# Four graph layers in one kernel: a software-pipelined loop becomes one written-out list per engine

## The edit

Each engine now runs one written-out list for all 32 groups, without a loop. In TensorE's list the digits behind a name are the PSUM banks that the piece takes: six banks rotate among all pieces, and before a piece writes a bank it waits for that bank's last readers. The two expert layers each have an output bank of their own. The residual stream lives in nine slots and is updated in place; small tiles have two to four buffers. Attention transposes the raw rows of x: the mean is taken out by a centred weight matrix, and 1/std is multiplied onto the projected values and scores. For the expert layers ScalarE normalises features 1 to 127 and feature 0 is set to one; since normalised features sum to zero, the weights are shifted by their row 0, and row 0 then holds the bias. The low half of a tile is taken from PSUM by VectorE, and the second expert layer has no `relu1` any more. `three` multiplies with both weight halves before it waits for the low data. Weights are loaded in nine parts that are waited for separately.

```diff
-PE_ORDER = [
-    (2, "f0_down5"), (4, "f1_up0"), (2, "f0_down6"), (2, "f0_down7"), (3, "g1_flip_probs"),
...
+PE_ORDER = """
+s_score:0 af:1 s_centre:2 s_rt0:3 ap:45 s_w1_f0_0:0 s_w1_f0_1:1 af:2 ap:30 af:2 s_rt1:1 s_w1_f1_0:2 s_w1_f1_1:1
+ar:4 as:5 ar:2 as:0 aq:3 am:4 ap:15 af:2 aq:0 ar:3 am:4 ap:01 as:5 af:2 pf:3 aq:4 ar:5 pr:0 am:1 as:2 ap:43 af:5
+pf:0 pt:2 pr:1 u0:2 u1:0 u2:3 aq:4 ar:1 am:2 u3:0 pt:4 ap:53 af:1 d0 u4:4 d1 u5:0 d2 d3 u6:2 u7:3 pf:5 d4 d5
...
-        def run(eng, order, pieces, setup=(), after=0):
-            with eng.Fori(DEPTH + 1, GROUPS) as t:
-                step(t, True)
...
+        def run(order, pieces):
+            seen = {}
+            for name in order.split():
+                name, _, where = name.partition(":")
+                g = seen.get(name, 0)
+                seen[name] = g + 1
+                if where:
+                    pieces[name](g, *[int(b) for b in where])
+                else:
+                    pieces[name](g)
...
+            def take(b, *use):
+                for signal, count in held[b]:
+                    pe.wait_ge(signal, count)
+                bank_of[use] = banks[b]
+                return banks[b]
+            def until(b, *readers):
+                held[b] = readers
...
-                M(bank[:, :], hi[w][:, cols], x_hi[:, :], start=start, stop=False)
-                M(bank[:, :], hi[w][:, cols], x_lo[:, :], start=False, stop=False)
-                return M(bank[:, :], lo[w][:, cols], x_hi[:, :], start=False, stop=stop)
+            def three(bank, w, cols, x_hi, x_lo, lo_ready, start, stop):
+                M(bank[:, :], hi[w][:, cols], x_hi[:, :], start=start, stop=False)
+                M(bank[:, :], lo[w][:, cols], x_hi[:, :], start=False, stop=False)
+                pe.wait_ge(*lo_ready)
+                return M(bank[:, :], hi[w][:, cols], x_lo[:, :], start=False, stop=stop)
...
+            def f1_gate(e):
+                def piece(g, b):
+                    bank = take(b, "g", e, g)
...
+                    pe.wait_ge(p1["spread_ready"], g + 1)
+                    M(bank[:, :], pick16[:, e, :], turn(p1["spread"], g)[:, :], start=True, stop=True)\
+                        .then_inc(f1["gate_done"], 1)
+                    until(b, (f1["gated_ready"], nth(g, e, E1)))
...
+            def p_apply(k):
...
+                        last = S.activation(q["normed"][:, b, 1:D], x_of(g)[:, b, 1:D], ACT.Identity,
+                                            scale=turn(q["rstd"], g)[:, b:b + 1],
+                                            bias=turn(q["shift"], g)[:, b:b + 1])
...
-                    V.tensor_tensor(f1["lo1"][e % 2][:, :], f1["relu1"][e % 2][:, :],
-                                    f1["hi1"][e % 2][:, :].bitcast(F32), ALU.subtract)\
...
+            def f1_low(e):
...
+                    V.scalar_tensor_tensor(turn(f1["lo1"], n)[:, :], bank_of["v", e, g][:, :], 0.0,
+                                           turn(f1["hi1"], n)[:, :].bitcast(F32), ALU.max,
+                                           ALU.subtract).then_inc(f1["lo1_ready"], 1)
...
+            def p_low(k, p):
...
+                    V.tensor_tensor(turn(p["lo"], g)[:, :], bank_of[k, "flip", g][:, :],
+                                    turn(p["hi"], g)[:, :].bitcast(F32), ALU.subtract).then_inc(p["lo_ready"], 1)
...
+            def g1_values(g):
...
+                    last = V.scalar_tensor_tensor(per_graph(turn(q["values"], g), b), src,
+                                                  turn(norm["b"]["rstd"], g)[:, b:b + 1], bias_g1[:, :],
+                                                  ALU.mult, ALU.add)
...
+            def g0_add(g):
...
+                V.tensor_tensor(flat(x_of(g)), flat(x_of(g)), flat(mixed_relu), ALU.add)\
+                    .then_inc(gnn["a"]["x_ready"], 1)
```

More of the change, by code:

```diff
@@ L99, in sb, with sbs @@
             return ctx.enter_context(nc.sbuf_tensor(name, shape, dt))
+        def sbs(name, count, shape, dt=F32):
+            return [sb(f"{name}_{i}", shape, dt) for i in range(count)]
         def sem(name):
             return ctx.enter_context(nc.semaphore(name))
[L105 to L118, removed]
+        banks = [ctx.enter_context(nc.psum_tensor(f"bank{i}", [P, T], F32)) for i in range(6)]
+        f0_out = ctx.enter_context(nc.psum_tensor("f0_out", [P, T], F32))
+        f1_out = ctx.enter_context(nc.psum_tensor("f1_out", [P, T], F32))
         ident = sb("ident", [P, P])
         ident16 = sb("ident16", [P, P], BF16)
+        centre = sb("centre", [P, P])
+        shift = sb("shift", [P, P])
         ones16 = sb("ones16", [KR, P], BF16)
         minus_half = sb("minus_half", [P, GB])
+        minus_one = sb("minus_one", [P, GB])
         eps_sb = sb("eps_sb", [P, GB])
@@ L132, in four_layer_kernel @@
         rt0 = sb("rt0", [P, E0])
-        rt0_b = sb("rt0_b", [P, E0])
+        rt2 = sb("rt2", [P, E1])
+        b2_f1 = sb("b2_f1", [P, E1])
+        w_g = sb("w_g", [P, 2, SC])
+        mask16 = sb("mask16", [P, CH * P], BF16)
+        w3_full = sb("w3_full", [P, H1])
+        hi = {n: sb(f"{n}_hi", [P, c], F32R) for n, c in (
+            ("w1_f0", CH * P), ("w2_f0", CH * P), ("rt1", P), ("w1_f1", H1), ("w2_f1", H1))}
+        lo = {n: sb(f"{n}_lo", [P, c], F32R) for n, c in (
+            ("w1_f0", CH * P), ("w2_f0", CH * P), ("rt1", P), ("w1_f1", H1), ("w2_f1", H1))}
@@ new lines, in four_layer_kernel @@
+        bias16 = {n: sb(f"{n}_16", [P, D], BF16) for n in ("b2_f0", "b3_f1")}
+        w_turned = sb("w_turned", [P, 2, D])
+        a_raw = sb("a_raw", [P, 2, 2])
+        w_raw = sb("w_raw", [P, 2, SC])
+        rt0_raw = sb("rt0_raw", [P, E0])
+        rt0_row = sb("rt0_row", [1, E0])
+        b1_row = sb("b1_row", [1, CH * P])
+        w1_f0_raw = sb("w1_f0_raw", [P, CH * P])
+        w1_f1_raw = sb("w1_f1_raw", [P, H1])
+        rt1_raw = sb("rt1_raw", [P, P])
+        w2_raw = {"w2_f0": sb("w2_f0_raw", [P, CH * P]), "w2_f1": sb("w2_f1_raw", [P, H1])}
@@ L151, in four_layer_kernel @@
[L151 to L165, removed]
+        b1_first = sb("b1_first", [P, E1 + 1, P])
+        pick_f32 = sb("pick_f32", [P, E1, P])
+        bias_raw = {n: sb(f"{n}_raw", [P, D]) for n in ("b2_f0", "b3_f1")}
+        bias_part = {n: sb(f"{n}_part", [P, D], BF16) for n in ("b2_f0", "b3_f1")}
+        xs = sbs("x", X_SLOTS, [P, GB, D])
         norm = {}
-        for k, src in (("g0", x0), ("p0", x1), ("g1", x2), ("p1", x3)):
+        for k in ("a", "p", "b", "q"):
@@ L171, in four_layer_kernel @@
             norm[k] = dict(
[L172 to L176, removed]
+                stats=sbs(f"{k}_stats", 2, [P, GB, 6]), mean_var=sbs(f"{k}_mean_var", 2, [P, GB, 2]),
@@ new lines, in four_layer_kernel @@
+                var_eps=sbs(f"{k}_var_eps", 2, [P, GB]), rstd=sbs(f"{k}_rstd", 2, [P, GB]),
+                **{s: sem(f"{k}_{s}") for s in ("stats_done", "var_ready", "eps_added", "rstd_ready", "flipped")})
+        for k in ("p", "q"):
+            norm[k].update(
+                minus_mean=sbs(f"{k}_minus_mean", 2, [P, GB]), shift=sbs(f"{k}_shift", 2, [P, GB]),
+                normed=sb(f"{k}_normed", [P, GB, D]),
+                **{s: sem(f"{k}_{s}") for s in ("mean_turned", "shift_ready", "normed_ready")})
@@ L220, in four_layer_kernel @@
-        p1 = dict(
-            full=sb("p1_full", [P, T]), hi=sb("p1_hi", [P, T], F32R), lo=sb("p1_lo", [P, T], F32R),
-            hidden=sb("p1_hidden", [P, T]),
-            t6={s: sb(f"p1_{s}", [P, GB, E1]) for s in (
-                "logits", "shifted", "exps", "ranked", "first", "others", "at_second", "ranked2", "second",
-                "gate1", "gate2", "gates", "rest1")},
-            t1={s: sb(f"p1_{s}", [P, GB]) for s in (
+            full=sb("p_full", [P, T]), hi=sbs("p_hi", 2, [P, T], F32R), lo=sbs("p_lo", 2, [P, T], F32R),
@@ new lines, in four_layer_kernel @@
+            top=sb("p_top", [P, GB]), at_top=sb("p_at_top", [P, GB, E0]), ranked=sb("p_ranked", [P, GB, E0]),
+            first=sb("p_first", [P, GB]), onehot=sb("p_onehot", [P, GB, REP, E0], BF16),
+            spread=sbs("p_spread", 2, [P, T], BF16),
+            link=sem("p_link"), LINKS=4,
+            **{s: sem(f"p_{s}") for s in ("full_ready", "hi_ready", "lo_ready", "logits_done", "onehot_ready",
+                                          "spread_flipped", "spread_ready")})
+        p1 = dict(
+            hi=sbs("q_hi", 2, [P, T], F32R), lo=sbs("q_lo", 2, [P, T], F32R),
+            hidden=sb("q_hidden", [P, T]),
+            t6={s: sb(f"q_{s}", [P, GB, E1]) for s in (
+                "shifted", "exps", "ranked", "first", "others", "at_second", "ranked2", "second",
+                "gate1", "gate2", "gates", "rest")},
+            t1={s: sb(f"q_{s}", [P, GB]) for s in (
@@ L234, in four_layer_kernel @@
+            spread=sbs("q_spread", 2, [P, T], BF16),
+            link=sem("q_link"), LINKS=20,
+            **{s: sem(f"q_{s}") for s in (
```

(246 more changed lines are left out.)

1533 lines of the change are left out of this document (804 added, 729 removed), and 35 rows, old and new, of tables (ACT_ORDER, DVE_ORDER, PE_ORDER).

## The computation

```python
x = x + relu(gat(layernorm(x), adj, W0, a0))          # attention, layer 0
x = x + ffn0(layernorm(x))                            # 32 experts of width 32, the best one per node
x = x + gat(layernorm(x), adj, W1, a1) + bias         # attention, layer 1
x = x + ffn1(layernorm(x))                            # 6 experts, three products each, best two per node

def gat(h, adj, W, a):
    Wh = h @ W
    e = leaky_relu((Wh @ a[:128])[:, :, None] + (Wh @ a[128:])[:, None, :], 0.2)
    return softmax(where(adj > 0, e, NEG)) @ Wh
def ffn0(x):
    e = argmax(x @ router.T + router_b)
    return relu(relu(x @ W1[e] + b1[e]) @ W2[e] + b2[e])
def ffn1(x):
    w, e = top_k(softmax(relu(x @ r1 + rb1) @ r2 + rb2), 2)
    h = relu(relu(x @ w1 + b1) @ w2 + b2)             # for all 6 experts
    return sum over the 2 of softmax(w) * (h @ w3 + b3)
```

## Baseline

| What | Before |
|---|---|
| Median of three runs | 1517.84 us |
| Profiled execution, own time | 1516.46 us |
| Its span in the trace | 1514.4 us |
| TensorE (PE) busy | 1346.3 us, 89% of the span |
| VectorE (DVE) busy | 1246.0 us, 82% |
| ScalarE (ACT) busy | 936.5 us, 62% |
| GpSimd (POOL) busy | 648.5 us, 43% |
| Low half in the first expert layer, VectorE from PSUM | 681 ns each |
| Low half in the second, VectorE from two SBUF tiles | 1102 ns each |
| Chain that ended last | PE 63%, DVE 21%, issue 9%, ACT 3% |

### Its profile

The page is one execution under the profiler, slowest core; times in us unless marked ns, Lnnn a source line. Parts: engine busy times, 40 slices in busy tenths (PEclk is TensorE's granted clock), DMA queues, the critical chain, the costliest instruction groups (busy, mean ns, idle before and its releaser), DMA issues.

```text
span 1514.4 us, 27655 instructions
## 1 busy us (share of the span) xinstructions
PE 1346.3 (89%) x6820; PEld 954.6 (63%) x6820; DVE 1246.0 (82%) x3782; ACT 936.5 (62%) x2113; POOL 648.5 (43%) x977
## 2 busy tenths in 40 slices
PE   2588999999999999999999999999999999999876
PEld 1456666667666666666666666666666766666543
DVE  5568888888888888888888889888888988887653
ACT  1245666666666766666666666667666666666544
POOL 3445444445444444544444454444444443443120
PEclk9989999999999999999999999999999999999999
DMA  3100000000000000000000000000000000000000
GB/s 114 35 22 22 28 22 22 18 23 28 28 28 21 28 14 21 28 28 28 21 28 14 21 28 28 28 21 28 14 21 28 28 28 21 28 14 8 15 8 14
DMA packets 72399, 37.71 MB, mean 25 GB/s; under 512 B 3889, under 2 KB 71601, under 8 KB 72369
## 3 DMA queue, kind: packets, MB, share of 16 engines
q1 hardware_dynamic: 71360, 37.04, 8.2%
q10 hardware_dynamic: 1008, 0.33, 0.1%
HBM read 28.97 MB, written 8.39 MB: 25 GB/s over the span
## 4 chain that ended last, share of the span: by engine, by line
PE 63%; DVE 21%; issue 9%; ACT 3%; POOL 1%; DVEq 1%; SPq 1%; DMA 0%; ACTq 0%; POOLq 0%
PE out_bank L1354 8%; PE hid_bank L1091 7%; PE hid_bank L1093 7%; PE hid_bank L1092 7%; DVE f_lo L1022 6%; PE out_bank L1091 4%; PE out_bank L1093 4%; PE out_bank L1092 4%; DVE f_gated L1035 4%; PE hid_bank L1292 3%; PE value_bank L1187 3%; PE gate_bank L1341 2%; DVE g_scores L846 2%; PE value_bank L1233 2%; DVE x L885 2%
## 5 line engine op out<-in xcount | busy, mean ns | idle before, releaser
L693 ACT ACTIVATE f_relu<-hid_bank,b_f 128x512 f32<-128x512 f32 x192 | 132.3, 689 | 219.0 <-PE hid_bank L1093 218.9
L1091 PE MATMUL hid_bank<-p_hi,w_f_hi 128*128 128x512 f32 x448 | 230.6, 515 | 1.4 <-ACT p_spread L646 1.4
L655 ACT ACTIVATE f_hi<-hid_bank 128x512 fp32r<-128x512 f32 x256 | 153.3, 599 | 121.5 <-PE hid_bank L1093 93.8
L1035 DVE TENSOR_TENSOR f_gated<-f_relu,gate_bank 128x512 f32<-128x512 f32 x192 | 130.8, 681 | 118.5 <-PE out_bank L1354 107.7
L1022 DVE TENSOR_TENSOR f_lo<-f_relu,f_hi 128x512 fp32r<-128x512 f32 x192 | 211.5, 1102 | 10.1 <-ACT f_hi L682 9.6
L1354 PE MATMUL out_bank<-f_gated,w_full 128*128 128x512 f32 x384 | 193.7, 600 | 0.6 <-DVE f_gated L1035 0.6
L519 POOL TENSOR_TENSOR p_lo<-p_full,p_hi 128x512 fp32r<-128x512 f32 x64 | 81.9, 1280 | 243.6 <-ACT p_full L613 243.6
L1006 DVE SCALAR_TENSOR_TENSOR f_lo<-hid_bank,f_hi 128x512 fp32r<-128x512 f32 x256 | 171.9, 681 | 8.9 <-ACT f_hi L655 5.6
L1093 PE MATMUL hid_bank<-p_hi,w_f_lo 128*128 128x512 f32 x448 | 178.9, 399 | 0.0
L1092 PE MATMUL hid_bank<-p_lo,w_f_hi 128*128 128x512 f32 x448 | 177.8, 397 | 0.0
L671 ACT ACTIVATE f_relu<-hid_bank,b_f 128x512 f32<-128x512 f32 x192 | 132.3, 689 | 2.3 <-PE hid_bank L1093 1.7
(11 more groups left out here) (155 smaller groups left out, 3334.6 us busy)
## 6 DMA issues: line engine op xcount, KB each, us to landing
g_adj<-in_adj SPq DMA_DIRECT2D x64, 256.0 KB, 3.1
x<-in_x SPq DMA_DIRECT2D x32, 256.0 KB, 2.9
out_x<-x SPq DMA_DIRECT2D x32, 256.0 KB, 2.3
w_f_raw<-in_f_w SPq DMA_DIRECT2D x2, 512.0 KB, 6.0
w_f_raw<-in_f_w SPq DMA_DIRECT2D x2, 384.0 KB, 6.9
b_f_raw<-in_f_b SPq DMA_DIRECT2D x1, 512.0 KB, 3.4
pick_f<-in_gate_pick SPq DMA_DIRECT2D x1, 384.0 KB, 4.2
w_full<-in_f_w SPq DMA_DIRECT2D x1, 384.0 KB, 4.8
```

The source lines that it names most:

```text
L655: nc.scalar.activation(f0["hi"][c % 3][:, :], f0_bank[c][:, :], ACT.Relu)\
L693: nc.scalar.activation(f1["relu2"][e % 2][:, :], f1_mid_bank[e][:, :], ACT.Relu, bias=b2_f1[:, e:e + 1])\
L1035: V.tensor_tensor(f1["gated"][e % 2][:, :], f1["relu2"][e % 2][:, :], gate_bank[:, :], ALU.mult).then_inc(f1["gated_ready"], 1)
L1091: M(bank[:, :], hi[w][:, cols], x_hi[:, :], start=start, stop=False)
```

## Timing with the edit

The kernel now needs 9.6% less time.

The kernel takes 1373.68 us (median of four runs, 1368.25 to 1374.28) against 1518.16 us before: a ratio of 0.9042, 95% interval 0.9018 to 0.9066. The forecast was 1412 us, between 1360 and 1465.

What follows compares the result with a forecast made beforehand. TensorE was taken to bound the kernel, with mainly its 168 idle us to win. 1518 - 55 (middle) - 18 (start) - 11 (end) - 20 (triples) = 1414, say 1412 us, between 1360 and 1465.

Steps and rivals of the forecast that it cites:

- Two waits on VectorE in the middle, 80 us, of which 55 would go: TensorE, middle 1240 us: gate matmul's wait (52.3 us) and second expert product's (27.4) shrink; 25 of 80 us idle kept.
- The triple (three matmuls with split weights and data) asks for the low half later: TensorE's matmul triples: the low half is awaited only ahead of the third matmul, helping cut the middle's idle time.
- The low half is cheaper because it comes from PSUM, 81 us off VectorE: VectorE, second expert layer: reading PSUM, not two SBUF tiles, takes 681 ns against 1102, some 81 us lighter.
- The rest of VectorE about even: VectorE loses two normalising passes and gains two low halves, an add and the value scaling: about even.
- GpSimd keeps only small work: GpSimd throughout the kernel: only small work stays there; the prediction gave this no time of its own.
- 18 us at the start, 11 at the end: TensorE idle: 18 of 58 us go at the start by later groups' attention, 11 of 31 at the end by interleaving.
- The first matmul of a triple hides 52 us of waiting, 20 would return: TensorE, 448 triples: first matmul 515 ns against 399 for the third, 52 us waiting counted busy; earlier start returns 20.
- The way to the other side: New wait inside 928 triples opens 0.15 us idle TensorE each, 139 us against 104 saved: about 1550 us; chance slower 0.07.

## Afterwards

### Why the prediction was right, and where its steps missed

The time, 1373.7 us, lies in the range of 1360 to 1465 us, 38 us below the 1412 forecast. The main cause of the gain: TensorE, on 93% of the chain that ends last, stopped waiting. Its idle time fell from 168 to 48 us and its busy time by 23. By the traces three waits make up about all of the 120 us of idle time that went: the gate matmul's for VectorE's product (63.3 us over the whole span, now none), the second expert product's for the low half (30.3, now 0.5) and those for GpSimd (31.7, now 4.9). The first went because a gate matmul now finds a free bank: with each gate matmul made to wait for the product before it again, in the new kernel, the time was 1460.8 us, 87 us more, and TensorE's trace showed 76.4 us of just that wait. The new order also needs a nearly empty GpSimd: with its load put back as additions, the time was 1487.6 us, 114 us more.

- **Two waits on VectorE in the middle, 80 us, of which 55 would go.** The mechanism was right, the size too small: 75 went, and 5 us of idle time stay in 1095 us.
- **The triple (three matmuls with split weights and data) asks for the low half later.** True, but not why that wait went. With the wait moved back ahead of the first matmul the kernel took 1379.4 us, some 6 us more: the list puts enough other matmuls in between.
- **The low half is cheaper because it comes from PSUM, 81 us off VectorE.** The size held (1102 to 684 ns). The reason is one of two, each enough alone. In the old kernel, with GpSimd about as busy (626 us), reading from PSUM brought it to 679 ns. In the new kernel the subtraction of two SBUF tiles, put back, took 692 ns, and the kernel 1385.7 us, 12 us more. TensorE's wait for the low half was gone in both (1.3 and 0.5 us). The form had been slow because GpSimd was reading SBUF beside it: the 90 of its 192 subtractions that took over 700 ns all began while GpSimd did so. The leaky relu on the scores of the second attention layer, also with both inputs in SBUF, takes 694 ns in the new kernel, 931 with GpSimd adding, 695 with GpSimd only writing. The Trainium skill says so in "SBUF — State Buffer", section "Who interferes with whom": a VectorE instruction with two SBUF inputs contends with a GpSimd instruction that reads SBUF, not with one that only writes it. The three means agree.
- **The rest of VectorE about even.** It missed: VectorE is busy 1067 us after 1246, 179 less and not 81. The added low halves, value scaling and addition (some 101 us) match the normalising passes that went (102 us). Of the 98 us beyond the 81, some 52 are operations no longer held up (leaky 934 to 693 ns, the one-hot 1082 to 685, the comparison with the top rank 930 to 175), 14 the two router additions that went, and 13 the attention mask, now made once for both layers.
- **GpSimd keeps only small work.** Named, and given no price. Additions of about the old size, put back on GpSimd, cost 114 us; memsets of nearly the same length, which leave VectorE alone, 76. So about two thirds go with GpSimd's own queue, where short links that TensorE needs stood behind long work. In both runs TensorE's granted clock was lower as well (a mean of 0.961 and 0.973 over the span, against 0.986, where 1 is the level of 2.4 GHz), and 38 and 20 us of these costs are its matmuls taking longer and not its waiting.
- **18 us at the start, 11 at the end.** Measured 30 and 15: too small, and the reason given, attention of later groups while the first waits, leaves out GpSimd. Its share of TensorE's waits at both ends went from 31.7 to 4.9 us, 27 of the 45 us that the ends gained. TensorE is busy 132 of the first 160 us and not 102.
- **The first matmul of a triple hides 52 us of waiting, 20 would return.** It missed. These matmuls show 522 ns now, as they showed 515: their long records are not the waiting it was taken for. Busy time did fall, by 23 us, so the number came out near by luck; which records lost it stays open.
- **The way to the other side**, a new wait inside 928 triples at 0.15 us each, did not come: TensorE idles 5 us in all in the middle.

The put-backs add to 87 + 114 + 12 + 6 = 219 us, more than the 144 gained, so they overlap and are no shares. In the old kernel the lighter low half was worth 55 us (1463.4 us), with 87 busy us less on VectorE and 115 less on ScalarE; in the new one putting it back cost 12, but with 77 us more on ScalarE and only 3 on VectorE, so the two are not the same test. What a lighter VectorE alone is worth in the new order stays open. Writing out the loop alone changed almost nothing (1516.3 us). The extra work on GpSimd was not arranged for by the lists; a list made for it was not tried, so 114 us is what it costs this order and not what it cost the old one. Nor did a run take the work off GpSimd in the old order, or give the old order the rotating banks: how the 144 us divide among order, banks and GpSimd is not shown.

### What to carry to other kernels

When one engine is busy 89% of the time, list its idle time by what ended each wait, and give a waiting operation a buffer of its own: the lighter low half alone left 54.6 of 63.3 us of the gate matmul's wait, and the new kernel with that wait put back lost 87 us although its other engines were lighter. Price what leaves an engine that looks idle: GpSimd was busy 43% of the time and made 1% of the chain that ended last, and still long operations put back there delayed short links in its own queue and VectorE beside it. A term read from the mean of pipelined records needs a second witness: the first matmul of a triple still showed 522 ns when TensorE had stopped waiting.

### What the runs showed of the hardware that was not expected

- A VectorE subtraction of two 128x512 tiles in SBUF took 686 ns in the median and up to 1735 in the kernel before, and 836 at most with GpSimd nearly empty (the subtraction put back into the new kernel).
- It goes both ways: 28 times in the kernel before, a 128x4 multiplication on GpSimd began after such a subtraction had, and took some 675 ns, where it took 213 in the median of the kernel after.
- Tiny operations suffer more in proportion: the 128x24 comparison with the top rank took 930 ns in the mean of the kernel before, where 28 of 32 ran beside a GpSimd addition of SBUF tiles, and 175 in the kernel after.
- More idle time did not mean a lower clock: the kernel before left TensorE idle for 168 us at a mean granted clock of 0.991, in waits of at most 0.9 us in its middle stretch; with memsets and additions on GpSimd it idled 105 and 124 us, in waits of up to 4.1 us, at 0.973 and 0.961.
- 32 groups written out in place of a loop with register waits moved the time by 0.1%, in a kernel of which TensorE is busy 88%.
